# A graph-attention layer and an attention layer in one kernel: load order, the start, and new orders

## The chip, the cores and the metric

One Trainium2 chip, all 8 cores. Each core runs the same program on its eighth of the batch. The time is device microseconds (us) of the slowest core.

## What is computed

The batch has 64 units of 128 rows by 256 features (float32); a core has 8 of them, called units 0 to 7, in pairs (groups) 0 to 3. All cores use the same weights.

```python
def L0(h, W, a, beta, mask):                 # graph attention, one head
    h = h @ W
    s1, s2 = h @ a[:256], h @ a[256:]
    e = leaky_relu(s1[:, :, None] + s2[:, None, :], 0.2) * mask
    att = softmax(e, axis=2)
    return elu(att @ h + beta * h)
def L1(x, w_qkv, w_proj, b, gamma, ln_beta, mask):   # 8 heads of 32
    q, k, v = split(x @ w_qkv)
    p = softmax(where(mask == 0, -inf, q k^T / sqrt(32)))
    o = (p @ v) @ w_proj + b
    return o + (layernorm(o) * gamma + ln_beta)
x = x + L0(relu(layernorm(x)), W, a, beta, adj)
x = x + L1(relu(layernorm(x)), w_qkv, w_proj, b, gamma, ln_beta, adj)
```

## The kernel before, in words

There is no loop over tiles: every engine has its own list of operations for the 8 units, written out by hand, and semaphores tie them together. Tables at the top of the file (`turns(...)`) say at which place of its engine's order each operation of a kind comes, and which PSUM bank (of eight) it uses. An engine takes its list strictly in order, so an operation whose input is late holds up all that stand behind it.

**Loads.** SyncE's queue loads x: unit 0, then the row `a`, unit 1, and pairs 1, 2 and 3 (units 2 and 3, 4 and 5, 6 and 7) as one transfer each, then `w_proj`, the two layer-norm rows and the bias rows. ScalarE's queue loads W (256 KB), the adjacency (64 KB), beta and `w_qkv` (768 KB, rows of 3 KB; x and W have rows of 1 KB).

**First layer, for each unit.** VectorE takes `layer_stats(0, u)`, `layer_moments(0, ...)` and `centred(u)` (z, x less its mean). TensorE turns z (`z_turn(0, u)`), ScalarE applies relu (`h_copy`), TensorE multiplies by W with two more columns, `W a1` and `W a2` (`gat_product`, 258 columns in two fp32 steps of two passes), ScalarE scales by 1/std from GpSimd (`hw_copy`), TensorE turns the s2 column (`s2_turn`), ScalarE makes the scores (`leaky`). Then `e0_masked`, `negate_max_0` (VectorE), `p0_exp` (ScalarE), `inverse_0`, `p0_scale`, `p0_turn`, `p0_t_copy`, `att0` (TensorE), `h_exp`, `elu_low`, `elu_high`.

The two columns `W a1`, `W a2` are made by the kernel: `spread_a` copies the row `a` to all partitions with a matmul of ones into a PSUM bank, and `w_times_a` on VectorE multiplies and sums. `ln_rows` are spread in the same way (`spread_ln`, and `ln_copy` on ScalarE).

**Second layer.** Normalised z is turned (`z_turn(1, u)`), split into a high and a low part (`h_high`, `h_low`), and q, k and v are made for a pair at a time with three products each, high by low, low by high, high by high (`q_product`, `k_product`, `v_product`, 12 matmuls); `w_qkv` is split in the same way by `wq_high` and `wq_low`. Then for each unit `scores`, `maxima`, `p_exp` in halves, `p_turn`, `p_t_copy`, `inv_spread`, `inv_turn`, `inv_copy`, `av`, `normalise`, `proj`, and layer norm with `layer_stats(2, u)`, `centre`, `residual`, `scale_y`, `add_residual` and the store. The last unit's result is finished on VectorE (`result(7)`).

`keep_warm(bank, n)` issues n matmuls on zeros, whose results nobody reads.

Of the kernel before, what the change touches and what calls it, by code (L numbers as in the profile page):

```python
# [14 lines left out]
P = 128  # L15
# [11 lines left out]
WQ_LOW_POOL = turns(2, 0)  # L27
WQ_LOW_DVE = turns(1)
V_ACT = turns(0, 2)
V_DVE = turns(1, 3)  # L30
Q_ACT = turns(0)
Q_DVE = turns(1, 2, 3)
K_ACT = turns(0, 1, 3)
K_DVE = turns(2)
P_T_ACT = turns((0, 1), (1, 1), (3, 0), (2, 1), (6, 1), (6, 0), (7, 0), (7, 1))
P_T_DVE = turns((1, 0), (0, 0), (2, 0), (3, 1), (4, 1), (5, 0), (4, 0), (5, 1))
INV_T_ACT = turns(1, 0, 3, 6, 7)
INV_T_DVE = turns(2, 4, 5)
POOL_RESULTS = turns(1, 0, 4, 3, 2, 5, 6)
DVE_RESULTS = turns(7)  # L40
INV_REP_POOL = turns(0)
INV_REP_DVE = turns(1, 2, 3, 4, 5, 6, 7)
GAT_PRODUCTS = turns(0, 1, 3, 2, 5, 4, 7, 6)
S2_TURNS = turns(0, 1, 3, 2, 5, 4, 6, 7)
P0_TURNS = turns(0, 1, 4, 3, 2, 5, 7, 6)
ATT0S = turns(0, 1, 4, 3, 2, 5, 7, 6)
K_PRODUCTS = turns(0, 1, 2, 3)
V_PRODUCTS = turns(0, 1, 2, 3)
Q_PRODUCTS = turns(0, 1, 2, 3)
SCORES = turns(1, 0, 2, 3, 4, 5, 6, 7)  # L50
P_TURNS = turns((1, 0), (0, 1), (0, 0), (2, 0), (1, 1), (2, 1), (3, 0), (3, 1), (4, 1), (5, 0), (4, 0), (5, 1), (6, 1), (6, 0), (7, 0), (7, 1))
INV_TURNS = turns(1, 0, 2, 3, 4, 5, 6, 7)
AVS = turns(0, 1, 2, 3, 4, 5, 6, 7)
PROJS = turns(1, 0, 2, 3, 4, 5, 6, 7)
HS = turns(0, 1, 3, 2, 4, 5, 7, 6)
HW_COPIES = turns(0, 1, 3, 2, 5, 4, 6, 7)
LEAKYS = turns(0, 1, 3, 2, 5, 4, 6, 7)
P0_EXPS = turns(0, 1, 2, 5, 3, 4, 6, 7)
P0_SCALES = turns(0, 1, 4, 3, 5, 2, 6, 7)
WQ_HIGHS = turns(1, 2, 0)  # L60
H_EXPS = turns(0, 1, 4, 3, 2, 5, 7, 6)
H_HIGHS = turns(0, 1, 3, 2, 5, 4, 6, 7)
# [1300 lines left out]
```

## Time and profile before

| | |
|---|---|
| time, median of 3 runs | 89.02 us (88.89 to 90.81) |
| the profiled execution | 89.7 us |
| span of its slowest core (7) | 87.9 us |
| spans of its eight cores | 85.5 to 87.9 us |
| busy on core 7: PE, DVE, ACT, POOL | 78.2, 66.6, 54.3, 38.8 us |

The profile is of one execution and shows its slowest core. PE is TensorE's matmuls, PEld its weight loads, DVE is VectorE, ACT ScalarE, POOL GpSimd, SP SyncE; a q behind a name is the engine's instruction queue. An engine's busy time counts the whole length of instructions that overlap in its pipeline, so the distance of two starts is less than the length of one.

### The profile page before, as it was taken

The page shows a single profiled execution, that of the slowest core. Times are in us where ns is not written, and L with a number is a line of the kernel's source. Part 1 is how long each engine was busy: PE and PEld are TensorE (multiplying, and loading weights), DVE is VectorE, ACT ScalarE, POOL GpSimd, SP SyncE. Part 2 cuts the span into 40 slices and gives each one's busy share as a digit, 9 for nine tenths or more (in the row PEclk, how much of TensorE's full clock was granted, in tenths as well). Part 3 has the DMA queues.
Part 4 walks back from the last instruction along what each step waited for, and adds up shares of the span by engine and source line. Part 5 has one row for each costly group of instructions (what it writes and reads, how often), then busy time and mean ns, then how long its engine had stood idle before and what let it go on. Part 6 is the DMA issues. An engine that isn't in the chain of part 4 may idle for free.

```text
span 87.9 us, 2026 instructions; the slowest of 8 cores (85.5 to 87.9 us)
## 1 busy us (share of the span) xinstructions
PE 78.2 (89%) x672; PEld 60.1 (68%) x672; DVE 66.6 (76%) x205; ACT 54.3 (62%) x217; POOL 38.8 (44%) x83
## 2 busy tenths in 40 slices
PE   4996539999989999999999999999999999899700
PEld 1234228887636899797989879787897787777400
DVE  5418095787947979879958897699989899977780
ACT  0501306799989994495985949879194572894100
POOL 5420052408491299990010043765302038977860
PEclk9999975999999999999999999999999999999998
DMA  1889920000000000000000000001001000031111
GB/s 22 240 140 286 319 100 0 0 4 0 7 4 0 0 0 0 0 0 0 7 0 4 0 7 0 0 0 63 8 0 63 0 0 7 0 112 67 60 60 60
DMA packets 3238, 3.60 MB, mean 41 GB/s; under 512 B 279, under 2 KB 2971, under 8 KB 3228
## 3 DMA queue, kind: packets, MB, share of 16 engines
q1 hardware_dynamic: 2538, 2.37, 8.9%
q10 hardware_dynamic: 690, 1.11, 4.6%
q8 instruction: 5, 0.08, 0.4%
q14 instruction: 5, 0.04, 0.1%
HBM read 2.43 MB, written 1.05 MB: 40 GB/s over the span
## 4 chain that ended last, share of the span: by engine, by line
PE 71%; DMA 10%; DVE 9%; ACT 2%; issue 2%; SPq 1%; POOLq 1%; POOL 0%
PE bank L311 17%; DMA xs<-in_x_dram 10%; PE bank L343 8%; PE bank L418 8%; PE bank L454 6%; PE bank L435 5%; PE score L410 4%; PE bank L336 4%; PE score L405 3%; PE bank L446 3%; DVE stats L882 3%; PE bank L357 2%; PE bank L451 2%; PE score L311 2%; PE score L357 1%
## 5 line engine op out<-in xcount | busy, mean ns | idle before, releaser
L729 ACT ACTIVATE p<-score,neg_max 128x128 f32<-128x128 f32 x64 | 22.5, 379 | 8.1 <-DVE neg_max L961 8.1
L729 ACT ACTIVATION_READ_ACCUMULATOR p<-score,neg_max 128x1 f32 x64 | 14.0, 218 | 0.0
L1224 POOL TENSOR_TENSOR var_eps<-moments,eps 128x1 f32<-128x1 f32 (+1 forms) x18 | 3.8, 211 | 20.0 <-DVE moments L888 19.9
L961 DVE TENSOR_REDUCE neg_max<-score 128x4 f32<-128x512 f32 x16 | 10.7, 683 | 1.2 <-PE score L410 1.0
L1237 POOL TENSOR_TENSOR rstd<-var_eps,minus_half 128x1 f32<-128x1 f32 (+1 forms) x18 | 11.1, 615 | 1.1
L311 PE MATMUL bank<-h_hi,wq_lo 128*128 128x256 f32 x32 | 9.6, 299 | 0.1
L418 PE MATMUL bank<-ident,p 128*128 128x128 f32 x64 | 9.6, 277 | 0.0
L311 PE MATMUL bank<-h_lo,wq_hi 128*128 128x256 f32 x32 | 9.0, 282 | 0.0
L311 PE MATMUL bank<-h_hi,wq_hi 128*128 128x256 f32 x32 | 9.0, 281 | 0.0
L460 PE MATMUL bank<-warm 128*128 128x512 bf16 x18 | 6.8, 504 | 1.9 <-DVE warm L1009 1.2
L343 PE MATMUL bank<-wx,h 128*128 128x258 f32 x32 | 8.4, 410 | 0.0
L454 PE MATMUL bank<-wp,inv_t 128*128 128x256 f32 x32 | 8.1, 379 | 0.0
L418 PEld LDWEIGHTS bank<-ident,p 128*128 128x128 f32 x64 | 7.3, 140 | 1.1 <-ACT inv_t L741 0.2
L1249 POOL TENSOR_TENSOR xs<-x,lnb_gamma 128x512 f32<-128x512 f32 x4 | 5.1, 1286 | 6.0 <-DVE x L944 5.9
L343 PEld LDWEIGHTS bank<-wx,h 128*128 128x128 f32 x32 | 6.4, 210 | 1.4 <-ACT h L674 0.2
L336 PE MATMUL bank<-ident,z 128*128 128x128 f32 x26 | 5.5, 312 | 1.7 <-DVE z L894 1.7
L1265 POOL TENSOR_TENSOR exp_h<-exp_h,z 128x256 f32<-128x256 f32 x7 | 5.1, 729 | 3.8 <-DVE z L999 3.3
L737 ACT ACTIVATE p_t<-bank 128x512 f32<-128x512 f32 x8 | 4.9, 611 | 3.0 <-PE bank L418 2.9
L311 PEld LDWEIGHTS bank<-h_hi,wq_lo 128*128 128x128 f32 x32 | 6.0, 188 | 0.5 <-DVE h_lo L907 0.3
L882 DVE BATCH_NORM_STATS2 stats<-xs 128x6 f32<-128x256 f32 x8 | 3.2, 418 | 3.9 <-DMA xs<-in_x_dram 3.9
L311 PEld LDWEIGHTS bank<-h_lo,wq_hi 128*128 128x128 f32 x32 | 6.0, 189 | 0.0
L311 PEld LDWEIGHTS bank<-h_hi,wq_hi 128*128 128x128 f32 x32 | 6.0, 188 | 0.0
(117 smaller groups left out, 198.6 us busy)
## 6 DMA issues: line engine op xcount, KB each, us to landing
out_dram<-exp_h SPq DMA_DIRECT2D x8, 128.0 KB, 1.7
xs<-in_x_dram SPq DMA_DIRECT2D x3, 256.0 KB, 9.4
wq<-in_L_gnn_w_qkv_dram ACTq DMA_DIRECT2D x1, 768.0 KB, 9.0
wx<-in_L_gnn_W_dram ACTq DMA_DIRECT2D x1, 256.0 KB, 3.2
xs<-in_x_dram SPq DMA_DIRECT2D x2, 128.0 KB, 3.9
wp<-in_L_gnn_w_proj_dram SPq DMA_DIRECT2D x1, 256.0 KB, 9.8
adj_sb<-in_adj_dram ACTq DMA_DIRECT2D x1, 64.0 KB, 3.3
bias_rows<-in_L_gnn_b_proj_dram SPq DMA_DIRECT2D x2, 1.0 KB
```

The source lines that it names most:

```text
L311: mm = pe.matmul(dst, lhs(i, c), rhs(j, c), start=(n == 0), stop=(n == 3 * C - 1))
L336: mm = pe.transpose(bk[Z_BANK[k][u]][:, c * N:(c + 1) * N], z[u][:, c * P:(c + 1) * P], ident[:, :])
L343: mm = pe.matmul(bk[HW_BANK[u]][:, 0:DS], h[g][:, c, b * N:(b + 1) * N], wx[:, c, :], start=(c == 0), stop=(c == C - 1))
L418: mm = pe.transpose(dst[:, i, :], p[u % NP][:, s * HC + i, :], ident[:, :])
L454: mm = pe.matmul(dst, o_t[u][:, c * N:(c + 1) * N], wp[:, c, :], start=False, stop=(c == C - 1))
L460: pe.matmul(bk[bank][:, :], warm[:, 0:P], warm[:, :], start=True, stop=True)
L729: ins = act.activation(p[u % NP][:, s * HC + j * C + c, :], src[:, j, c, :], ACT.Exp, bias=neg_max[u][:, s, j, c:c + 1], accum_out=sums[u] ...
L882: dve.bn_stats(stats[k][g][:, b, :], src).then_inc(stats_ready[k], 1)
L961: dve.tensor_reduce(neg_max[u][:, s, :, :], score_half(s), AX_X, ALU.max, negate=True).then_inc(max_ready, 1)
L1237: pool.tensor_tensor(rstd[k][g][:, cols], var_eps[k][g][:, cols], minus_half[:, cols], ALU.pow).then_inc(rstd_ready[k], 1)
L1249: pool.tensor_tensor(xs[g][:, :, :], x1[g][:, :, :], lnb_m1.unsqueeze(1).broadcast_to([P, PAIR, D]), ALU.add).then_inc(x1b_ready, 1)
L1265: pool.tensor_tensor(y[u][:, :], y[u][:, :], res[u][:, :], ALU.add).then_inc(pool_out_ready, 1)
```

## The change

1. x pair 3 moves from the end of SyncE's x loads to ScalarE's queue, behind beta and ahead of `w_qkv`.
2. `spread_a` is done in two halves of 256 columns in two banks, the second half of the row first, with one `keep_warm` between; five `keep_warm` matmuls stand ahead instead of eight. `w_times_a` is called once for each half.
3. The first two graph products are `gat_product_without_sums` (256 columns), and `gat_sums` does the two `W a` columns later with four matmuls each.
4. The layer-norm rows are loaded broadcast to 128 partitions, after `w_qkv` has landed; `spread_ln`, `ln_copy` and two clears are gone, and GpSimd takes one from ln_beta (`ln_beta_less_one`).
5. All orders, bank tables and the shares of the engines are new. Among them: GpSimd does all eight `inv_spread` (one before), VectorE five of the `norm` (one before) and two of the `wq_low` (one before), and 16 `keep_warm` stand in TensorE's order instead of 18.

The diff, cut to the start, the loads and the end:

```diff
             load_x_unit(1)
             load_x_pair(1)
             load_x_pair(2)
-            load_x_pair(3)
             sp.dma_start(wp[:, :, :], ...).then_inc(wp_loaded, 16)
             sp.wait_ge(rows_cleared, 1)
-            sp.dma_start(ln_rows[0:1, 0:D], ln_beta...).then_inc(ln_loaded, 16)
-            sp.dma_start(ln_rows[0:1, D:2 * D], ln_gamma...).then_inc(ln_loaded, 16)
...
+            sp.wait_ge(wq_loaded, 16)
+            sp.dma_start(lnb[:, :], ln_beta...broadcast_to([P, D])).then_inc(ln_loaded, 16)
+            sp.dma_start(gamma[:, :], ln_gamma...broadcast_to([P, D])).then_inc(ln_loaded, 16)
...
             act.dma_start(beta_row[:, :], ...).then_inc(beta_loaded, 16)
+            act.dma_start(xs[3][:, :, :], x[3 * PAIR:4 * PAIR, :, :]...).then_inc(x_loaded[4], 16)
             act.dma_start(wq[:, :, :], ...).then_inc(wq_loaded, 16)
```

```diff
# TensorE, the start
-            keep_warm(7, 8)
-            spread_a(7)
+            keep_warm(7, 5)
+            spread_a(1)
+            keep_warm(6, 1)
+            spread_a(0)
+            keep_warm(5, 1)
+            spread_beta()
             pe.wait_ge(pool_const, 1)
-            keep_warm(6, 2)
             z_turn(0, 0)
-            spread_beta(5)
-            pe.wait_ge(wa_ready, 1)
-            pe.wait_ge(wa_ready, 1)
-            keep_warm(7, 4)
-            gat_product(0)
+            pe.wait_ge(wa_ready, 2)
+            keep_warm(7, 3)
+            z_turn(0, 1)
+            gat_product_without_sums(0)
+            gat_product_without_sums(1)
+            pe.wait_ge(wa_ready, 2)
+            gat_sums(0)
+            gat_sums(1)
+            z_turn(0, 2)
             s2_turn(0)
-            z_turn(0, 1)
-            keep_warm(6, 1)
             z_turn(0, 3)
-            pe.wait_ge(leaky_ready, LEAKYS[0])
-            z_turn(0, 2)
-            gat_product(1)
-            pe.wait_ge(h_ready, HS[2])
-            gat_product(3)
+            s2_turn(1)
+            gat_product(2)
...
# VectorE, the start
-            def w_times_a():
+            def w_times_a(i):
                 dve.wait_ge(w_loaded, 16)
-                dve.wait_ge(a_spread, 1)
+                dve.wait_ge(a_spread, i + 1)
...
             centred(0)
-            w_times_a()
-            beta_identity()
-            mask()
+            w_times_a(1)
             layer_stats(0, 1)
+            layer_moments(0, 1)
+            centred(1)
+            w_times_a(0)
             layer_stats(0, 2)
             layer_stats(0, 3)
-            layer_moments(0, 1)
-            centred(1)
+            layer_stats(0, 4)
             layer_moments(0, 2, 3)
-            centred(3)
-            centred(2)
+            layer_stats(0, 6)
+            centred(2)
+            layer_stats(0, 5)
+            layer_moments(0, 4, 5)
+            centred(3)
```

```diff
# TensorE, the end
-            av(6)
-            p_turn(7, 1)
-            pe.wait_ge(o_t_ready, NORMALISED[6])
-            proj(6)
-            pe.wait_ge(p_t_act, P_T_ACT[7, 1])
+            p_turn(7, 1)
+            av(6)
+            pe.wait_ge(y_ready, CENTRES[4])
             inv_turn(7)
             av(7)
+            pe.wait_ge(o_t_ready, NORMALISED[6])
+            proj(6)
             pe.wait_ge(o_t_ready, NORMALISED[7])
             proj(7)
# VectorE, the end
             layer_stats(2, 7)
             layer_moments(2, 7)
+            residual(6)
+            centre(7)
             residual(7)
-            centre(7)
             result(7)
# GpSimd, the end
             inverse_std(2, 6)
+            add_eps(2, 7)
             scale_y(6)
+            inverse_std(2, 7)
             add_residual(6)
-            add_eps(2, 7)
-            inverse_std(2, 7)
# SyncE, the end
             store(5)
+            store(7)
             store(6)
-            store(7)
```

## Rows read from the trace of the kernel before

**Rows 1.** The page, busy time and the span in 40 slices of 2.2 us.
```profile
PE 78.2 (89%) x672; PEld 60.1 (68%) x672; DVE 66.6 (76%) x205; ACT 54.3 (62%) x217; POOL 38.8 (44%) x83
PE   4996539999989999999999999999999999899700
```

**Rows 2.** Span and mean granted TensorE clock, two of the cores.
```profile
core 5: 86.1 us, clock 0.995
core 7: 87.9 us, clock 0.977
```

**Rows 3.** The chain that ended last, core 7: start, us, what.
```profile
2.04 8.94 DMA xs<-in_x_dram
24.20 1.05 PE bank L328 x2
...
84.66 0.59 POOLq L128
```

**Rows 4.** PE in order of time, core 7; in brackets the idle time before and its releaser.
```profile
6.47 0.38 PE L336 MATMUL bank<-ident,z 128*128 128x128 f32 x2
8.72 1.03 PE L343 MATMUL bank<-wx,h 128*128 128x258 f32 x4
12.31 0.69 PE L336 MATMUL bank<-ident,z 128*128 128x128 f32 x2 [1.67 <-DVE z L894]
14.07 2.63 PE L343 MATMUL bank<-wx,h 128*128 128x258 f32 x8
29.39 0.39 PE L311 MATMUL bank<-h_hi,wq_lo 128*128 128x256 f32 x1
35.00 0.60 PE L405 MATMUL score<-mask_add,ident_bf 128*128 128x256 bf16 x4
82.41 0.38 PE L451 MATMUL bank<-bias_parts,pick 128*128 128x256 f32 x1 [0.55 <-DVE inv_t L987]
```

**Rows 5.** The same view of core 5, the second and third graph product.
```profile
12.87 2.01 PE L343 MATMUL bank<-wx,h 128*128 128x258 f32 x8
```

**Rows 6.** DVE in order of time, core 7.
```profile
6.26 0.42 DVE L848 CUSTOM_DVE_ANT_0 a_scratch<-wx,bank 128x256 f32<-128x256 f32 x1 [1.92 <-PE bank L319]
11.01 0.75 DVE L882 BATCH_NORM_STATS2 stats<-xs 128x6 f32<-128x256 f32 x2 [2.62 <-DMA xs<-in_x_dram]
12.44 0.61 DVE L894 TENSOR_SCALAR z<-xs,moments 128x256 f32<-128x256 f32 x2
```

**Rows 7.** The page, issues: KB of one, median us from issue to landing.
```profile
xs<-in_x_dram SPq DMA_DIRECT2D x3, 256.0 KB, 9.4
wq<-in_L_gnn_w_qkv_dram ACTq DMA_DIRECT2D x1, 768.0 KB, 9.0
```

**Rows 8.** DMA queues of core 7 up to 9 us (q10 ScalarE's, q1 SyncE's): packets, MB.
```profile
q10 hardware_dynamic: 647, 1.02, 41.3%
q1 hardware_dynamic: 579, 0.55, 27.9%
```

**Rows 9.** The same up to 10 us.
```profile
q10 hardware_dynamic: 682, 1.10, 40.0%
q1 hardware_dynamic: 855, 0.82, 33.5%
```

**Rows 10.** Stretches of core 7: PE, PEld, DVE, ACT, POOL busy, PEclk, DMA share, GB/s.
```profile
8.00:9.00 1.00, 1.00 (x6) 0.63 (x5) 0.39 (x2) 0.00 (x0) 0.00 (x0) 1.00 0.86 285
12.00:15.00 3.00, 2.69 (x10) 2.19 (x11) 2.04 (x10) 1.45 (x5) 1.66 (x4) 0.52 0.04 14
```

**Rows 11.** ACT in order of time, core 7.
```profile
19.04 0.50 ACT L687 ACTIVATE hw<-bank,rstd 128x258 f32<-128x258 f32 x1
19.40 0.66 ACT L660 ACTIVATE wq_hi<-wq 128x512 fp32r<-128x512 f32 x1
```

**Rows 12.** POOL in order of time, core 7, the end.
```profile
82.89 0.61 POOL L1260 TENSOR_TENSOR exp_h<-exp_h,rstd 128x256 f32<-128x256 f32 x1 [0.24 <-DVE exp_h L992]
83.58 0.72 POOL L1265 TENSOR_TENSOR exp_h<-exp_h,z 128x256 f32<-128x256 f32 x1
```

More of the change, by code:

```diff
@@ L489, in _ @@
[L489 to L490 removed]
+            att0(1)
+            s2_turn(5)
+            gat_product(7)
+            pe.wait_ge(leaky_ready, LEAKYS[5])
+            gat_product(6)
             pe.wait_ge(leaky_ready, LEAKYS[3])
             gat_product(4)
[L493 to L501 removed]
@@ L553, in _ @@
+            pe.wait_ge(p_t_act, P_T_ACT[1, 1])
+            z_turn(1, 5)
+            k_product(1)
             pe.wait_ge(h_hi_ready, H_HIGHS[5])
             pe.wait_ge(h_lo_ready, H_LOWS[5])
-            v_product(1)
-            wait_h1(2)
-            k_product(2)
-            pe.wait_ge(v_dve, V_DVE[1])
+            p_turn(0, 0)
+            inv_turn(1)
             p_turn(0, 1)
-            inv_turn(1)
             wait_qk(1)
-            pe.wait_ge(p_ready, P_EXPS[0, 0])
-            scores(2)
@@ L577, in _ @@
[L577 to L579 removed]
+            z_turn(1, 4)
             av(1)
[L581 to L584 removed]
             pe.wait_ge(pool_const, 3)
@@ L1078, in _ @@
             elu_high(2)
+            p0_t_copy(4)
+            p0_t_copy(5)
+            layer_stats(1, 2)
             layer_stats(1, 3)
-            inverse_0(6, 7)
-            layer_stats(1, 2)
             layer_moments(1, 2, 3)
-            elu_high(4)
+            p0_t_copy(7)
+            p0_t_copy(6)
+            norm(2)
+            elu_low(4)
+            norm(3)
+            elu_high(4)
+            maxima(1, 0)
+            h_low(2)
+            h_low(3)
+            maxima(1, 1)
+            elu_low(5)
@@ L1097, in _ @@
+            bias_low()
+            layer_stats(1, 6)
+            q_copy(1)
+            h_low(5)
+            k_copy(1)
+            inverse(0)
+            inv_copy(1)
+            p_t_copy(0, 1)
+            p_t_copy(0, 0)
+            maxima(3, 1)
+            maxima(3, 0)
+            normalise(0)
             elu_low(7)
+            normalise(1)
             elu_high(7)
+            h_low(4)
             layer_stats(1, 7)
-            inverse(1)
-            p_t_copy(1, 0)
-            h_low(5)
@@ L1123, in _ @@
-            maxima(3, 1)
-            normalise(1)
-            layer_stats(1, 6)
+            residual(0)
             layer_moments(1, 6, 7)
             inverse(3)
-            inv_spread(3)
+            p_t_copy(3, 1)
+            layer_stats(2, 0)
+            layer_moments(2, 0)
+            dve.wait_ge(ln_loaded, 32)
+            centre(0)
+            norm(7)
+            norm(6)
+            maxima(2, 1)
+            p_t_copy(3, 0)
+            h_low(6)
+            maxima(2, 0)
+            inv_copy(3)
@@ L1129, in _ @@
+            k_copy(2)
+            inverse(2)
+            v_copy(2)
+            maxima(4, 1)
+            maxima(4, 0)
+            p_t_copy(2, 0)
+            normalise(3)
             residual(1)
@@ L1301, in _ @@
             add_eps(1, 6, 7)
+            inv_spread(3)
             negate_mean(6, 7)
             inverse_std(1, 6, 7)
-            norm(7)
-            norm(6)
-            add_eps(2, 1)
-            inverse_std(2, 1)
-            scale_y(1)
-            add_residual(1)
             add_eps(2, 0)
```

721 lines of the change are left out of this document (345 added, 376 removed).

## The prediction

> **What bounds the kernel now.** I read the page first, then the cores, the chain, and the engines in order of time. TensorE is busy 78.2 of 87.9 us, and its slices are full from the seventh on but for the last ones [rows 1]. What idle it has lies at the start. So the kernel is a start, then a long run in which TensorE goes from one operation to the next, then a tail.
>
> The start: on core 7 the first graph product begins at 8.72; then TensorE waits 1.67 us until 12.31, for z of unit 1 [rows 4]. VectorE reads units 2 and 3 before it takes the moments of unit 1, and x pair 1 landed only at 2.04 + 8.94 = 10.98 [rows 3], where VectorE had stood for 2.62 us [rows 6]. TensorE's granted clock then fell: 0.52 of full from 12 to 15 us, so mostly the lower level (1.2 of 2.4 GHz), after TensorE had idled those 1.67 us [rows 4, 10]. The price: the two products after it took 2.63 us on core 7, and 2.01 on core 5, which kept its clock and ended 1.8 us sooner [rows 2, 4, 5]. Core 5 was at its second product at 12.87, core 7 at 14.07 [rows 4, 5]. The slowest core is thus the one whose pair 1 came late.
>
> **The change, part by part.** I follow core 7 and compare by work left: at a place where the new kernel has the same products left, how much earlier or later is it?
>
> *Loads.* Up to 9 us ScalarE's queue had moved 647 packets and SyncE's 579, and a us later 682 and 855: once `w_qkv` is nearly through, x gets nearly everything [rows 8, 9]. From 8 to 9 us 285 KB moved [rows 10]. Of the 647, 385 are W, adjacency and beta (320 KB), the others 3 KB each, so the two queues have taken turns at roughly one packet each. SyncE's pair 1 ends at its packet 513, pair 2 at 769 (one per KB of x, one for `a`). Before, 769 lies between 579 and 855, at about 9.7 us, and pair 2 landed at about 2.5 + 9.4 = 11.9 [rows 7 to 9], 2.2 us behind its last packet.
> Now pair 3 goes in 256 packets of 1 KB ahead of those of 3 KB. With turns one for one, pair 1 ends when 513 KB and 513 packets of the other queue (449 KB) have moved, 0.96 MB; pair 3 when 0.64 and 0.58 have, 1.22 MB; pair 2 when 769 KB and 769 packets have, and of these 128 are `w_qkv`'s: 0.77 + 0.32 + 0.26 + 0.38 = 1.73 MB. At 9.0 us 1.57 MB had moved, and the rate is 285 KB/us: last packets at 6.9, 7.8 and 9.6. With 2.0 to 2.2 us more, pair 1 lands at 8.9 (bounds 7.5 and 10.98), pair 3 at 9.9, pair 2 at 11.8 (bounds 9.7, with no lag at all, and 12.3). So pair 1 gains 2 us and pair 2 nothing, since it goes beside `w_qkv` as before.
> A rule of the Trainium skill bears on this ("DMA: Bandwidth & Descriptors", Queues, rings and completion order): an engine's increment of the semaphore waits for all its earlier writes, across queues, so x's landing also waits for `w_qkv` data in flight. That speaks for the change as far as pair 1 goes, and it agrees with the 2.2 us above; pair 2 still lands among `w_qkv`'s writes.
>
> *The a spread.* `w_times_a` of the second half stands first on VectorE and waits for two increments of `a_spread`, which are both halves. It starts as before, at about 6.1 (before 6.26 [rows 6]), as three `keep_warm` less are made up by one between the halves and the wait for the row. The split gives 0 to 0.3 us. Then unit 1's stats, moments and z come in between, so the second half ends at about 8.65 (bounds 8.4 and 9.4) against about 7.7 before (6.26 and four of 0.34 to 0.42 [rows 6]).
>
> *The split products.* TensorE waits for both halves ahead of `keep_warm(7, 3)`, that is ahead of both products "without sums". The split hides nothing, and its eight extra matmuls cost. They have two columns, which no row shows; a transposition of 128 columns starts every 0.11 us (two make the 0.38 of the row at 6.47, with some 0.16 of pipeline behind the last [rows 4]). So 8 x 0.11 = 0.9 us, bounds 0.4 and 1.5. In all: wait until 8.8, warm 0.64, z turn 0.22, two products of 0.86, sums 0.9, end at 12.3 with two units done. Before, only one was done at 9.75.
>
> *The wait that takes the old one's place.* VectorE now has `layer_stats(0, 4)`, which needs pair 2, ahead of the moments of units 2 and 3, and unit 6 ahead of `centred(2)`. From 11.8: stats 0.35, moments 0.25, stats 0.35, z 0.35, ready at 13.2 (before, z of unit 2 came at 13.05, end of the 12.44 row [rows 6]). Behind it on TensorE stand `z_turn(0, 2)`, and behind that `s2_turn(0)` and thus all of unit 0's softmax. TensorE idles 0.9 us there. Laid out by hand with distances of starts (h or exp 0.26, hw_copy 0.36, wq_high 0.52 from 19.04 and 19.40 [rows 11], graph product 0.86), there are further holes of 0.3 to 0.6 us, at product 5, `s2_turn(3)` and `s2_turn(4)`, where ScalarE is late. `k_product(0)` starts at 28.1 (27.6 if pair 2 is at 11.2), before at 29.39 [rows 4]. It then has two `att0` and two p0 turns more ahead of it, 2 x 0.43 + 2 x 0.11 = 1.08. Gain: 29.39 - 28.1 - 1.08 = 0.2 us. In it are the end of `spread_ln`, 1.05 us on the chain [rows 3], and that no clock fall was counted for the new kernel.
>
> *The middle.* After `scores(1)` VectorE has norm, elu and `maxima(1, 0)` ahead of `h_low(2)`, on which `v_product(0)` waits. I get a hole of about 0.7 us where before, from 29.39 on, there was none. The rest I take as full as before. Loss 0.6 (0 to 1). Moved work (`inv_spread` to GpSimd, norms and copies to VectorE) balances within a us on engines that aren't the bound; uncovered, it would be late maxima, 0.3 us or so for each unit.
> The layer-norm rows are asked for after `w_qkv` (11 to 12 us) and needed in the middle of the run: nothing. SyncE has no store to make then.
>
> *The tail.* `proj(6)` now fills the wait of 0.55 us ahead of `proj(7)` [rows 4]. But after the last moments GpSimd has `scale_y(6)`, 0.61, ahead of the root of unit 7 (0.59 on the chain), and VectorE one more residual, which this hides; then `add_residual(6)`, 0.72, and the store of unit 6 stands last [rows 3, 12]. The root is 0.65 later. I take 0.4 for the issue of one store behind the other (0 to 0.6). Loss 0.65 + 0.4 - 0.55 = 0.5 us (-0.5 to 1).
>
> *Sum.* -0.2 + 0.6 + 0.5 = +0.9 us by this arithmetic. A hole that slack elsewhere fills costs less than its length, so I take +0.5. The profiled execution took 89.7, of which 87.9 are span; the median is 89.02. So 89.5.
>
> **Rivals.**
> *Faster: the data come early.* If pair 2 lands by 9.7 (the queues don't take turns one for one, or the lag of 2.2 goes away with `w_qkv`), z of unit 2 is ready before the sums end: the 0.9 us hole goes, and with it half of the following ones (0.5). The middle hole of 0.6 goes too, as VectorE is ahead. And the slowest core is no longer set by a clock fall. 89.5 - 2.0 = 87.5; with sums at 0.4 instead of 0.9, 87.0. For it: core 5's 86.1 with an early pair 1. Against: the order of VectorE. Chance 0.22.
> *Slower: the clock.* TensorE idles from about 6.9 to 8.8 behind `z_turn(0, 0)`, longer than the 1.67 us before core 7's fall, and has several holes from 12 to 24. A fall costs between 0.6 us (the two products) and 1.8 (all that core 7 is behind core 5) [rows 2, 4, 5]; the middle is 1.2. If the slowest core falls twice where I counted none: 89.5 + 2 x 1.2 less what holes absorb (0.8) = 91.1. It decides if the granted clock of the slowest core is under 0.96. Chance 0.2.
> *The loads do nothing.* Pair 1 is as late as before; then `z_turn(0, 1)` isn't touched (unit 1 came by itself), and unit 2 waits for pair 2 anyway. 89.5 to 90. This is inside the forecast.
>
> **Chances.** The forecast and its neighbours 0.58, faster 0.22, slower 0.20. A measurement of this kernel can tell 2% from no change. Under 87.24: 0.22. Over 90.8: 0.2. The range holds the rivals' inner parts: 87.0 to 91.2.
>
> **What would show it.** Right: VectorE's longest DMA wait stands at the stats of unit 4, at 11 to 12 us; TensorE's wait for `wx` ends at about 8.7 with the products behind it; the sums' eight matmuls last about 0.9; TensorE idle before `z_turn(0, 2)`; `k_product(0)` at 28; after the last stats, GpSimd's scale ahead of the root. Wrong: stats of unit 4 before 10 us, `k_product(0)` before 27, or a first dense slice that is free of holes from 9 us on; or a clock line with more than one dip.

## The result, and the profile after

The changed kernel takes 93.80 us (median of four executions, 93.74 to 94.15), the kernel before 89.09 beside it on the same chip: ratio 1.051, 95% interval 1.047 to 1.056. It is slower by 4.7 us, outside the predicted range. (Some executions ran some per cent longer with the cores of one die at a lower clock; ratios and intervals leave them out.) The profiled execution took 93.78 us, of which 92.0 are span. It was 89.7 and 87.9 before, so 4.1 us of the profiled difference lie in the span.

The page of the kernel after, and its cores (answers to [rows 1, 2]):

```profile
span 92.0 us, 2039 instructions; the slowest of 8 cores (90.3 to 92.0 us)
PE 81.1 (88%) x678; PEld 61.7 (67%) x678; DVE 67.7 (74%) x205; ACT 52.4 (57%) x212; POOL 37.8 (41%) x86
PE   4698799999986996999999999999999999999500
PEclk9999999999999999999999999999999999999997
```
```profile
core 3: 90.3 us, clock 0.985
core 7: 92.0 us, clock 0.993
```

Here no core is the exception. The best core of the new kernel is slower than the worst of the old, which had stood at 87.9 [rows 2]. The dense part of the TensorE line starts a slice earlier than before, yet has open places in the slices that begin at 27.6 and 34.5 us. Busy time rose by 2.9 us for almost the same instructions: something ran slower, not only later.

TensorE of core 7 in order of time (answers to [rows 4]):

```profile
4.25 1.19 PE L319 MATMUL bank<-a_row,ones_row 1*128 1x256 f32 x2 [0.75 <-DMA a_row<-in_L_gnn_a_dram]
5.90 1.22 PE L319 MATMUL bank<-a_row,ones_row 1*128 1x256 f32 x2
8.10 0.69 PE L331 MATMUL bank<-ident,z 128*128 128x128 f32 x2
9.75 1.46 PE L467 MATMUL bank<-warm 128*128 128x512 bf16 x3 [0.96 <-DVE wx L852]
11.01 0.63 PE L331 MATMUL bank<-ident,z 128*128 128x128 f32 x2
11.44 4.78 PE L337 MATMUL bank<-wx,h 128*128 128x256 f32 x16
16.07 0.42 PE L331 MATMUL bank<-ident,z 128*128 128x128 f32 x2
17.05 0.70 PE L337 MATMUL bank<-wx,h 128*128 128x258 f32 x2
30.22 0.47 PE L311 MATMUL bank<-h_hi,wq_lo 128*128 128x256 f32 x1
34.38 0.61 PE L412 MATMUL score<-mask_add,ident_bf 128*128 128x256 bf16 x4
36.31 0.44 PE L331 MATMUL bank<-ident,z 128*128 128x128 f32 x2 [0.67 <-DVE z L904]
36.98 0.44 PE L331 MATMUL bank<-ident,z 128*128 128x128 f32 x2 [0.22 <-DVE z L904]
```

The row to look at is the sixth: the two products and their sums, sixteen matmuls, take 4.78 us. Two products took 2.01 on a core that kept its clock [rows 5], and I had given products and sums 2.6 together. The turn of unit 1 ahead of it (11.01, 0.63) took 0.38 in [rows 4]. `k_product(0)` came at 30.22, forecast at 28.1.

The same core's stretches: PE, PEld, DVE, ACT, POOL busy, PEclk, DMA share, GB/s (answers to [rows 10]):

```profile
8.00:12.00 4.00, 3.04 (x10) 1.77 (x11) 2.33 (x11) 0.71 (x2) 0.74 (x2) 1.00 0.70 245
12.00:16.00 4.00, 4.00 (x16) 3.34 (x15) 2.68 (x12) 0.33 (x2) 2.05 (x4) 1.00 0.29 64
```

The granted clock reads 1.00 in both. By the durations TensorE began the products at half rate, which is the lower level of 1.2 GHz: the three warm matmuls ahead of them took 1.46 us, and take 0.82 at full rate (experiment 3). It rose within the sixteen, since the row behind them has 0.42 for two turns that took 0.63 ahead of them. At the start of this span the clock line can't be trusted; the length of a matmul of known shape can.

VectorE of core 7 (answers to [rows 6]), and GpSimd beside its fifth row:

```profile
7.28 0.42 DVE L852 CUSTOM_DVE_ANT_0 a_scratch<-wx,bank 128x256 f32<-128x256 f32 x1 [2.72 <-PE bank L319]
9.27 0.41 DVE L852 CUSTOM_DVE_ANT_0 a_scratch<-wx,bank 128x256 f32<-128x256 f32 x1
12.04 0.43 DVE L886 BATCH_NORM_STATS2 stats<-xs 128x6 f32<-128x256 f32 x1 [1.64 <-DMA xs<-in_x_dram]
12.84 0.34 DVE L898 TENSOR_SCALAR z<-xs,moments 128x256 f32<-128x256 f32 x1
34.91 1.35 DVE L904 TENSOR_SCALAR z<-x,neg_mean,rstd 128x256 f32<-128x256 f32 x1 [0.48 <-POOL rstd L1247]
36.52 0.40 DVE L904 TENSOR_SCALAR z<-x,neg_mean,rstd 128x256 f32<-128x256 f32 x1
```
```profile
34.84 1.26 POOL L1222 TENSOR_TENSOR wq_lo<-wq,wq_hi 128x512 fp32r<-128x512 f32 x1
87.29 0.61 POOL L1270 TENSOR_TENSOR exp_h<-exp_h,rstd 128x256 f32<-128x256 f32 x1
87.86 0.55 POOL L1247 TENSOR_TENSOR rstd<-var_eps,minus_half 128x1 f32<-128x1 f32 x1
88.38 0.72 POOL L1275 TENSOR_TENSOR exp_h<-exp_h,z 128x256 f32<-128x256 f32 x1
```

Column 1 of W a starts at 7.28, a us after [rows 6], behind both halves of the spread (the second ends at 7.1); so `wx` is whole at 9.7, not at 8.7. The wait for pair 2 stands where I had put it, at 12.04, and z of unit 2 is ready at 13.2, as forecast. But then TensorE was still busy with the slow products until 16.1, so that z lay idle for three us.

The sum by work left, core 7: at `k_product(0)` the new kernel is 0.8 us later and has two `att0` and two p0 turns more to do (1.1 us): 1.9 lost. From there to `scores(0)` it takes 11.54 against 10.62 and does 12 matmuls of the q, k and v products (0.12 us each) less and four matmuls of `att0` (0.21 us each) more: 1.5 to 1.7 lost. From `scores(0)` (41.76, before 40.01) to the end it takes 50.24 against 47.9, of which 1.65 are 14 matmuls of the q, k and v products that the kernel before had done by then: 0.6 to 0.7 lost. Together 4.1.

One relation helps with all that follows: in the changed kernel the span is the start of the third graph product plus 74.9 to 75.1 us on every core (92.0 - 17.05 on core 7; 90.3 - 15.41 on core 3). A us at the start is a us at the end.

### The profile page after: what moved, and what is told of

It reads as the page before. It is cut to its first block, busy times and chain, and to the rows that moved or that the text cites. A ratio compares the mean times of both kernels' runs of the same rounds, so it can differ in the third digit from the quotient of the medians.

```text
span 92.0 us, 2039 instructions; the slowest of 8 cores (90.3 to 92.0 us)
## 1 busy us (share of the span) xinstructions
PE 81.1 (88%) x678; PEld 61.7 (67%) x678; DVE 67.7 (74%) x205; ACT 52.4 (57%) x212; POOL 37.8 (41%) x86
## 3 DMA queue, kind: packets, MB, share of 16 engines
HBM read 2.69 MB, written 1.05 MB: 41 GB/s over the span
## 4 chain that ended last, share of the span: by engine, by line
PE 59%; ACT 11%; DVE 9%; POOL 8%; issue 5%; DMA 3%; SPq 0%; POOLq 0%; DVEq 0%
PE bank L311 16%; PE bank L425 8%; PE score L417 5%; PE bank L337 5%; PE bank L461 5%; PE score L412 4%; PE bank L442 4%; DMA a_row<-in_L_gnn_a_dram 3%; ACT hw L697 3%; PE bank L467 3%; POOL rstd L1247 3%; PE bank L319 3%; PE bank L453 2%; ACT e L701 2%; PE bank L331 2%
## 5 line engine op out<-in xcount | busy, mean ns | idle before, releaser
L1259 POOL TENSOR_TENSOR xs<-x,lnb_m 128x512 f32<-128x512 f32 x4 | 5.1, 1279 | 12.3 <-DVE x L948 12.3
L337 PE MATMUL bank<-wx,h 128*128 128x258 f32 (+2 forms) x36 | 9.9, 424 | 0.0
L1264 POOL COPY inv_rep<-inv_sum 128x256 f32<-128x256 f32 x8 | 3.2, 396 | 13.6 <-DVE inv_sum L975 13.4
L337 PEld LDWEIGHTS bank<-wx,h 128*128 128x128 f32 x36 | 7.6, 241 | 1.7 <-ACT h L684 0.2
L311 PE MATMUL bank<-h_hi,wq_lo 128*128 128x256 f32 x28 | 8.5, 304 | 0.0
L311 PE MATMUL bank<-h_lo,wq_hi 128*128 128x256 f32 x28 | 7.9, 282 | 0.0
L467 PEld LDWEIGHTS bank<-warm 128*128 128x128 bf16 x16 | 1.5, 114 | 6.5 <-issue 2.4
L417 PE MATMUL score<-k,q 32*128 32x128 f32 x128 | 5.8, 296 | 0.0
L461 PEld LDWEIGHTS bank<-wp,inv_t 128*128 128x128 f32 x32 | 5.5, 190 | 0.4
L971 DVE COPY p_t<-bank 128x512 f32<-128x512 f32 x8 | 5.4, 681 | 0.3 <-PE bank L425 0.2
```

What stands on the lines that cost most here:

```text
L311: mm = pe.matmul(dst, lhs(i, c), rhs(j, c), start=(n == 0), stop=(n == 3 * C - 1))
L337: mm = pe.matmul(bk[HW_BANK[u]][:, first:last], h[g][:, c, b * N:(b + 1) * N], wx[:, c, first:last], start=(c == 0), stop=(c == C - 1))
L417: mm = pe.matmul(bk[j][:, c * N:(c + 1) * N], q[g][rows, c, tok], k[g][rows, c, tok], start=False, stop=True, skip_group_check=True)
L461: mm = pe.matmul(dst, o_t[u][:, c * N:(c + 1) * N], wp[:, c, :], start=False, stop=(c == C - 1))
L467: pe.matmul(bk[bank][:, :], warm[:, 0:P], warm[:, :], start=True, stop=True)
L971: dve.tensor_copy(p_t[u % NP][:, s * HC:(s + 1) * HC, :], heads(bk[PT_BANK[u, s]])[:, :, :]).then_inc(p_t_dve, 1)
```

## The experiments

Eighteen kernels; the time of each stands against runs of the kernel before on the same chip. In brackets the 95% interval of the ratio; for the changed kernel it is 1.047 to 1.056. Gains over the changed kernel are differences from its 93.80 us. "Third product" is the start of the third graph product.

**1. Is a cold TensorE at the start dear by itself?** The kernel before with five warm matmuls:
```
-            keep_warm(7, 8)
+            keep_warm(7, 5)
```


> The kernel before with five keep_warm matmuls ahead of spread_a instead of eight, and nothing else changed. Theory A (the loss of 4.7 us is mostly that TensorE works at its lower clock until about 15 us, since too little is issued ahead of the first wait): all cores get through the start at half speed as in the changed kernel; on core 7 of the kernel before the first graph product took 1.03 us for four matmuls, here 1.7 to 2.0, and the kernel takes 90.5 to 91.5 us. Theory B (orders and waits of the changed kernel, above all the stats of unit 4 ahead of the moments of units 2 and 3): no change, 88.8 to 89.4 us, as the row a is waited for anyway.


Measured 89.04 us, ratio 0.999 (0.996 to 1.002). All eight cores ran the spread of `a` at half rate (2.04 us; 1.39 on core 7 before), and cores 1, 4 and 7 the whole first product too. Core 7, whose mean granted clock reads 1.000:
```profile
9.27 1.93 PE L343 MATMUL bank<-wx,h 128*128 128x258 f32 x4
12.82 2.01 PE L343 MATMUL bank<-wx,h 128*128 128x258 f32 x8
```
1.93 instead of 1.03 [rows 4], and nothing lost: the next product waited for pair 1 anyhow. The low rate costs only where TensorE is what is waited for. The kernel before shows the same: its cores 0, 1 and 5 ran the spread in 2.04 to 2.07 us, with eight warm matmuls ahead of it, and ended 1.5 to 1.8 us ahead of core 7. So a cold start explains no loss in the old order; what it costs in the new one the next experiments show.

**2. The changed kernel with eight.**
```
-            keep_warm(7, 5)
+            keep_warm(7, 8)
```


> The changed kernel with eight keep_warm matmuls ahead of the first half of the spread instead of five. Theory A: the clock rises at about 5 us on most cores as before, the 16 matmuls of the first two products take 2.6 us instead of 4.8 and the kernel takes 91 to 92 us. Theory B: no change or 0.5 us slower (93.8 to 94.3), as the spread starts later by what is added.


Measured 94.30, 1.058 (1.055 to 1.061), half a us slower. The sixteen matmuls still took 3.16 to 4.81 us. On five cores TensorE reached the full rate in the spreads and was back at half behind the wait for `wx` of 1.25 to 1.63 us; on cores 1, 3 and 4 it hadn't risen at all. And the spreads come later.

**3. Eight, and four more ahead of the wait.**
```
+            keep_warm(7, 8)      # for (7, 5)
             z_turn(0, 0)
+            keep_warm(3, 4)
             pe.wait_ge(wa_ready, 2)
```


> The changed kernel with eight keep_warm matmuls at the start and four more between z_turn(0, 0) and the wait for the W a columns, so that TensorE has no gap of 1 us ahead of the first products. Theory A (the lower clock through the first two products costs 2 us, and single gaps keep it low): the 16 matmuls take 2.6 to 3.3 us on most cores, gat_product(2) starts at 14.5 to 15.5 instead of 15.4 to 17.05, and the kernel takes 91.5 to 92.8 us. Theory C (the clock stays low whatever is filled in, and the start only moves): 93.8 to 94.8.


Measured 93.46, 1.051 (1.045 to 1.057). On seven of eight cores the sixteen matmuls were at the full rate. Core 4:
```profile
8.76 0.82 PE L467 MATMUL bank<-warm 128*128 128x512 bf16 x3 [0.76 <-DVE wx L853]
9.64 2.68 PE L337 MATMUL bank<-wx,h 128*128 128x256 f32 x16
13.16 1.14 PE L337 MATMUL bank<-wx,h 128*128 128x258 f32 x4
```
2.68 where they were up to 4.78, third product at 13.16 and a span of 88.0 = 13.16 + 74.8. But the slowest core decides, and that is core 6 (91.6), the one that had the low rate from the head on, into the products:
```profile
12.49 3.31 PE L337 MATMUL bank<-wx,h 128*128 128x256 f32 x16
```
Its third product came at 16.64. Next is core 1 (91.3), where the products ended at 12.8 with the full rate, and then:
```profile
13.83 0.44 PE L331 MATMUL bank<-ident,z 128*128 128x128 f32 x2 [0.88 <-DVE z L899]
16.75 3.00 PE L337 MATMUL bank<-wx,h 128*128 128x258 f32 x8
```
The wait for z of unit 2 that I had forecast, 0.88 us, and a fall behind it (3.00 for eight matmuls that take 2.01). The full rate uncovers that wait, on four of the seven cores (0.19 to 0.88 us). On core 3 (91.1) the warm matmuls and spreads ahead of the products were at the low rate too.

**4. The loads alone, both ways.** The kernel before with pair 3 on ScalarE's queue, and the changed one with it back on SyncE's:
```
             load_x_pair(2)
-            load_x_pair(3)
...
+            act.dma_start(xs[3][:, :, :], x[3 * PAIR:4 * PAIR, :, :].rearrange("b n d -> n b d")).then_inc(x_loaded[4], 16)
             act.dma_start(wq
```


> The kernel before with one part of the change alone: x pair 3 on ScalarE's queue ahead of w_qkv. Pair 1 lands 1 to 1.5 us sooner (as in the changed kernel, where it landed at 9.64 against 10.98), so the wait of VectorE ahead of the stats of unit 2 shrinks from 2.62 us to about 1.3. If the start sets the time: 88.0 us (87.4 to 88.6). If the load order is what costs: over 89.6.

> The changed kernel with x pair 3 back as the last of SyncE's x loads. Theory A: pair 3 then lands at about 12.5, after which the stats of unit 6, ahead of z of unit 2 on VectorE, end at 12.9, and z of unit 2 at 13.3; TensorE is busy until 15 to 16 anyway: 93.6 to 94.1 us. If the new load order is what costs in this kernel: under 93.2.


Before with the new loads: 89.12, 0.999 (0.995 to 1.002). After with the old loads: 94.38, 1.061 (1.055 to 1.067), 0.6 us worse than the changed kernel, and each of its runs (94.20 and up) above each of that one's. The loads are no part of the loss; in the new order they help.

**5. VectorE's order.** Moments and z of units 2 and 3 ahead of the statistics of 4 and 6:
```
-            layer_stats(0, 4)
             layer_moments(0, 2, 3)
-            layer_stats(0, 6)
             centred(2)
-            layer_stats(0, 5)
-            layer_moments(0, 4, 5)
             centred(3)
+            layer_stats(0, 4)
+            layer_stats(0, 6)
+            layer_stats(0, 5)
+            layer_moments(0, 4, 5)
```


> The changed kernel with the moments and z of units 2 and 3 ahead of the stats of units 4 and 6 on VectorE. Theory B: z of unit 2 is ready at 10.9 instead of 13.2 us, and the time falls by 1 to 2 us, to 92 to 93. Theory A: TensorE is busy with the first products until 16 us anyway, so nothing changes: 93.5 to 94.1 us.


Measured 94.27, 1.058 (1.055 to 1.060): no gain, rather half a us lost, more than either theory had; why is open. The wait that I had made the bound of the start isn't one, because the slow products cover it.

**6. The first wait for `wx` taken out**, its warm matmuls put in its place in another bank, so that only the sums wait:
```
             z_turn(0, 0)
-            pe.wait_ge(wa_ready, 2)
-            keep_warm(7, 3)
+            keep_warm(3, 3)
```


> The changed kernel with the first of the two waits for the W a columns taken out (the warm matmuls behind it write bank 3), so that the two products without sums really run ahead of the columns. Theory A: they run at the lower clock, but from 9.2 instead of 11.4 us on core 7; only the sums (1.2 us at that clock) stand behind the columns, and gat_product(2) starts when z of units 2 and 3 is there, at 14 to 14.5 us: 91.2 to 92.3 us. Theory B (the late z of unit 2 sets the start): no more than 0.5 us of gain, 93.3 or more.


Measured 92.67, 1.041 (1.031 to 1.050): 1.1 us better. (The intervals touch, but the times behind them, 92.5 to 92.8, all lie below the lowest of the changed kernel, 93.74.) The products start a us earlier (10.46 on core 7), still at half rate to begin with (2.87 to 4.32 for the sixteen, 4.25 on core 7). So it wasn't the wait of 0.96 us that held the clock down.

**7. No split products**, plain `gat_product(0)` and `(1)`:
```
-            gat_product_without_sums(0)
-            gat_product_without_sums(1)
-            pe.wait_ge(wa_ready, 2)
-            gat_sums(0)
-            gat_sums(1)
+            gat_product(0)
+            gat_product(1)
```


> The changed kernel with plain products of 258 columns for units 0 and 1 behind the wait for the W a columns, in place of the split ones. The eight extra matmuls of two columns go. Theory A with the sums as a cost of their own: at the lower clock they are 1.15 us, so gat_product(2) starts 1.1 us sooner on every core, and the kernel takes 92.6 to 92.9 us. Rival (z of units 2 and 3 would be late instead): under 0.4 us of gain, 93.4 or more.


Measured 92.94, 1.042 (1.034 to 1.051): 0.9 us better, again with intervals that touch and times (92.8 to 93.0) that don't. The sums cost the kernel the 0.9 us of the forecast, which had them at the full rate; at the low one they were expected to take 1.15.

**8. GpSimd's wq work away from `norm(2)`**:
```
             x1_beta(0)
+            wq_low(2)
             x1_beta(1)
             ...
             inverse_std(1, 2, 3)
-            wq_low(2)
```
(and `wq_high(2)` ahead of `p0_exp(5)`)


> The changed kernel with wq_high(2) and wq_low(2) earlier, so that GpSimd's 1.28 us subtraction doesn't run beside VectorE's norm(2). Theory D (norm(2), 1.35 us against 0.41 for the others, is held up by the SBUF port that the two engines share, and this costs a us in the stretch from scores(1) to scores(0), 7.4 us): norm(2) takes 0.4, the stretch takes 6.4 to 6.8, and the kernel 93.0 to 93.4 us, less if wq_low(0) on VectorE is held up instead. Rival (the stretch is set by ScalarE and the order, not by that norm): the stretch stays at 7.2 to 7.4 and the time at 93.8.


Measured 93.36, 1.052 (1.043 to 1.060). The stretch did what was asked. VectorE, core 7:
```profile
34.99 0.41 DVE L904 TENSOR_SCALAR z<-x,neg_mean,rstd 128x256 f32<-128x256 f32 x1 [0.49 <-POOL rstd L1247]
35.65 0.41 DVE L904 TENSOR_SCALAR z<-x,neg_mean,rstd 128x256 f32<-128x256 f32 x1
```
0.41 instead of 1.35, and from `scores(1)` to `scores(0)` 6.44 instead of 7.38 us. But `wq_low(2)` now stood beside `wq_low(0)`, the same on VectorE:
```profile
29.54 1.59 DVE L867 TENSOR_TENSOR wq_lo<-wq,wq_hi 128x512 fp32r<-128x512 f32 x1
```
```profile
29.31 1.28 POOL L1222 TENSOR_TENSOR wq_lo<-wq,wq_hi 128x512 fp32r<-128x512 f32 x1 [0.91 <-ACT wq_hi L674]
```
1.59 instead of 0.68 (29.84 of the changed kernel). From `k_product(0)` to `scores(1)` it took 4.5 instead of 4.15. The mechanism is shown, and moved elsewhere; a gain in time (0.44 by the medians) is not shown, as the intervals lie on each other.

**9. Several at once**: eight warm matmuls, no first wait with five in its place, 8, and the tail's order of 14 below.
```
-            pe.wait_ge(wa_ready, 2)
-            keep_warm(7, 3)
+            keep_warm(3, 5)
```


> The changed kernel with four mends: eight keep_warm at the start, no wait for the columns ahead of the split products and five warm matmuls before them, wq_high(2) and wq_low(2) earlier, and GpSimd's root of unit 7 ahead of the scaling of unit 6. If the costs are apart and add up: start -1.5, port -0.5, tail -0.3, so 91.2 to 91.8 us; still slower than the kernel before, by what the new orders cost in the stretch behind the graph products. If one cover hides the others: over 92.3.


Measured 92.18, 1.034 (1.023 to 1.045), between the two forecasts. Core 2 was at full rate, third product at 12.62, span 86.3. Cores 3 to 7 went into the products at half rate (3.31 to 3.70 for the sixteen, spans of 90.0 to 90.3). The wait for the `a` row doesn't tell them apart: core 5 had stood 0.35 us for it behind the eight warm matmuls, cores 3, 4, 6 and 7 not at all, nor had core 2; and core 0, which had stood 0.42 us, ran its spreads at the full rate.

**10. The ln rows alone**, in the kernel before: loaded spread to all partitions, no `spread_ln` on TensorE.
```
-            pe.wait_ge(pool_const, 3)
-            spread_ln(7)
```


> The kernel before with part 4 of the change alone (layer-norm rows loaded broadcast behind w_qkv; no spread_ln and ln_copy). spread_ln is 1.05 us on the chain, in a stretch where TensorE has hardly a gap: 88.0 to 88.3 us if TensorE is the bound there. If the stretch is bound by ScalarE and VectorE (the place is 1.3 us before a wait of 0.42 us on ScalarE): 88.6 to 89.1.


Measured 88.99, 0.997 (0.993 to 1.001). From the second product to `scores(1)` it took 20.0 to 20.1 us instead of 20.3 (cores whose rate did not fall). The 1.05 us of `spread_ln` on the chain [rows 3] were worth 0.2 to 0.3 there, and no change in the time is excluded.

**11. Unit 1 taken at once**, in the kernel before with 4 and 10: its moments and z ahead of the statistics of units 2 and 3, its product ahead of the turn of 3.
```
             layer_stats(0, 1)
+            layer_moments(0, 1)
+            centred(1)
             layer_stats(0, 2)
             layer_stats(0, 3)
-            layer_moments(0, 1)
-            centred(1)
```


> The kernel before with parts 1 and 4 of the change, and unit 1 taken at once: its moments and z ahead of the stats of units 2 and 3 on VectorE, and its z turn and graph product behind those of unit 0 on TensorE. TensorE then has 0.87 us less to do when pair 1 lands, and no gap of over 1.5 us, so the clock shouldn't fall: 86.8 to 87.6 us. If the time is set behind the graph products by another engine: 88.0 to 88.6.


Measured 90.52, 1.015 (1.007 to 1.024): slower. The second product came early (11.29 us on core 5) and the third 2.3 us behind it; what follows needs unit 3 as well, and `scores(0)` came at 38.05 on that core (38.19 before). An early unit 1 alone buys nothing. The time is that of cores 2 and 6 (88.6 each), which had the low rate up to the end of the first product (1.93 us); cores 5 and 7, at the full rate, ended at 86.2. With the next product close behind the first, the low rate at the head costs, where in the old order it did not.

**12. Each half waits for its own.** In the changed kernel the second half of `a` is spread first, but the product with it waits for the count of both.
```
             def w_times_a(i):
-                dve.wait_ge(a_spread, i + 1)
+                dve.wait_ge(a_spread, 2 - i)
```


> The changed kernel with each half of the product with W waiting for its own half of the spread. In the changed kernel both waited for the second half, which ends at 7.2 us on core 7 although the first half is there at 5.4. Theory A, the start is a chain through the W a columns and the sums behind them: column 1 is taken from about 5.5 us, the columns are ready near 8 to 8.5 instead of 9.7, the third graph product starts 1 to 1.5 us earlier than 17.05 (15.5 to 16 on core 7) and the span follows it one for one: 92.3 to 92.9 us. Theory B, the gap that the wait leaves is only moved and VectorE's z of unit 2, behind pair 2's landing at 12.0 us, takes the place of the columns: 93.4 to 93.8, the third product not before 16.5.


Measured 92.75, 1.038 (1.034 to 1.042): 1.05 us better, by one line. VectorE and TensorE of core 7:
```profile
5.15 0.42 DVE L852 CUSTOM_DVE_ANT_0 a_scratch<-wx,bank 128x256 f32<-128x256 f32 x1 [1.18 <-PE bank L319]
7.51 0.41 DVE L852 CUSTOM_DVE_ANT_0 a_scratch<-wx,bank 128x256 f32<-128x256 f32 x1
```
```profile
9.85 2.95 PE L337 MATMUL bank<-wx,h 128*128 128x256 f32 x16
13.64 1.14 PE L337 MATMUL bank<-wx,h 128*128 128x258 f32 x4
```
Columns whole at 7.9 and no wait of TensorE. The `a` row also landed 0.4 us earlier here; from its spread to the products it took 6.0 us instead of 7.2. The slowest core is core 2, products at 11.07, 4.22 us long, third product at 16.12, span 91.1 = 16.12 + 75.0.

**13. Both, 12 and 5.**


> The same, and the moments and z of units 2 and 3 ahead of the statistics of units 4 and 6 on VectorE. Where z of unit 2 is what the third product waits for after the columns came forward, this gives another 0.3 to 0.5 us over the run with the split wait alone; where the sixteen matmuls at the lower clock (4.8 us on core 7) end last, nothing (within 0.2).


Measured 92.94, 1.039 (1.035 to 1.043): nothing on top. With the products at the lower level z of unit 2 isn't what is waited for.

**14. GpSimd's order at the end.**
```
-            scale_y(6)
             inverse_std(2, 7)
+            scale_y(6)
             add_residual(6)
```


> The changed kernel with GpSimd's inverse deviation of unit 7 ahead of the scaling of unit 6's residual. The chain at the end waits 0.33 us for GpSimd's inverse deviation. If that is on the path: 0.3 to 0.5 us faster than the changed kernel (93.3 to 93.5). If the last addition of unit 6 then ends last in its place: no change (93.6 to 93.9).


Measured 93.48, 1.047 (1.042 to 1.051). 0.3 us better by the medians, as forecast for it, but intervals and runs overlap: not proven.

**15. The mends together**: 12, 6, 8 and 14.


> The changed kernel with all mends that looked useful: each half waits for its own, the first wait for the columns ahead of the graph products replaced by three matmuls that keep TensorE running, GpSimd's wq work away from norm(2), and GpSimd's order at the end. If start (about 2 us), port (up to 0.9) and end (0.3) add up: 90.6 to 91.4 us. If the gains overlap, as they did before (92.2 with the first wait gone, port and end order): 92 to 92.5. None of the theories has it below the kernel before.


Measured 91.35, 1.023 (1.019 to 1.027): they add up to 2.45 us, half of the loss. Its cores and core 7's stretches on both sides of `scores(0)`:
```profile
core 2: 87.9 us, clock 0.990
core 7: 89.3 us, clock 0.983
```
```profile
0.00:39.48 39.48, 34.98 (x188) 24.38 (x188) 27.98 (x110) 24.22 (x82) 15.73 (x40) 1.00 0.29 69
39.48:85.00 45.52, 44.45 (x492) 36.24 (x490) 37.82 (x94) 28.30 (x130) 20.48 (x44) 1.00 0.05 18
```
`scores(0)` is 0.5 us earlier than before (39.48 against 40.01), and from there on it takes 1.9 more (49.8 against 47.9), in which TensorE is busy all but throughout. It has 98 matmuls of the q, k and v products left where the kernel before had 84, and 14 of them are 1.65 us. So the order of the middle mostly defers work; the start is still what it lacks: in the kernel before, cores 0, 1, 3, 5 and 6 were at `scores(0)` at 37.5 to 38.5 with those matmuls done. The third product of the mended kernel starts at 13.9 to 15.5, behind sixteen matmuls of 3.10 to 4.17 us.

**16. The parts that cost nothing, together**: the kernel before with 1, 4 and 10.


> The kernel before with those parts of the change that cost nothing alone: pair 3 on the second load queue, the ln rows loaded spread to all partitions behind wq without a spread on TensorE, five warm matmuls instead of eight. Alone they were 0.999, 0.997 and 0.999 of the kernel before. If they are independent the sum is 88.6 us (ratio 0.995); if they overlap, no change; if the ln rows' broadcast collides with the loads in their new order, up to 1.01.


Measured 89.00 against 89.24, five rounds, 0.997 (0.994 to 0.999): a quarter of a us better than the kernel before; no version did better. These parts cost nothing in the old orders, so the loss comes with the rest: the order of the start, the split products and the new orders.

**17. Every mend, and eight warm matmuls**: 15 with the order of 5, `keep_warm(7, 8)` at the head and five in place of the wait.


> The changed kernel with eight warm matmuls at the head and all mends: each half waits for its own, no first wait for the columns (five warm matmuls there), VectorE's moments and z of units 2 and 3 ahead of the statistics of 4 and 6, GpSimd's wq work away from norm(2), GpSimd's order at the end. Theory A, the start is set by the rate: where TensorE is at full rate by the first product (sixteen matmuls in 2.7 us) the third product starts at 12.6 to 13.5 and the span is 86 to 87.5, and where the a row's wait leaves it at the lower level (3.3 to 4.2 us) the span is 89 to 90; the slowest core is of the second kind, so 91.5 to 92.3 us. Theory B, columns that come early enough make the rate unimportant: 90.0 to 91.0 us, below the run with the mends and five warm matmuls (91.35). On cores at full rate the wait for z of unit 2 (0.8 us in the run with the mends, core 7) should be under 0.5 us with VectorE's order mended.


Measured 92.03, 1.031 (1.025 to 1.037). The cores fall apart in two kinds, much as the first theory has it. Cores 4 and 7, spans, then each one's products:
```profile
core 4: 86.7 us, clock 0.981
core 7: 90.3 us, clock 0.993
```
```profile
8.58 2.68 PE L337 MATMUL bank<-wx,h 128*128 128x256 f32 x16
```
```profile
11.81 3.76 PE L337 MATMUL bank<-wx,h 128*128 128x256 f32 x16
```
Six cores did the products at the full rate. Cores 3, 4 and 6 of them have 86.7 to 87.0; cores 1 and 7, at half rate from the head on, 89.8 and 90.3. The program is the same, so the rate of the start is worth 3 us where the data are early. The other three waited 1.10 to 1.68 us for the next z, behind x that landed later: cores 0 and 2 have 88.2 and 87.8, and core 5, which fell to the low rate behind that wait (mean clock 0.966), 89.9. The time is that of the slowest kind. And even the best cores only come near to those of the kernel before (85.5 to 86.4 but for the three late ones).

## Why the prediction was wrong, point by point

- **The start, at the wrong rate.** I costed it from durations of the kernel before, where TensorE was at full rate on core 7 by its first product, behind fourteen warm matmuls: warm 0.64, products 0.86 each, sums 0.9, end at 12.3. The next operation started at 16.07 on core 7. Of these 3.8 us (0.9 of them the forecast gave to the wait behind the sums) 0.95 are the later columns, 0.6 the three warm matmuls (1.26 to the next start), 0.2 the z turn and 2.0 the sixteen (4.63 to the next start). Experiments: the sixteen take 2.68 against up to 4.78 (3), and on whole cores the rate is worth 3 us (17). I had named the clock as a rival, with 0.2 and 91.1 us. It names the right engine and the right level of the clock, but I looked for a *fall* after the wait for `wx`; what happened is that TensorE had not risen by the products. The sign I gave for it, a mean granted clock under 0.96, could not show it: core 7 reads 0.993. The old trace could have warned me. I took core 5 for the core that kept its clock; it had run the head at the low rate, its four warm matmuls in 1.76 us where core 7 took 1.02, and reached the full rate only by its first product:
```profile
8.62 1.76 PE L460 MATMUL bank<-warm 128*128 128x512 bf16 x4
```

  Of the 4.7 us the mends of 15 take away 2.45, with the low rate left as it was. That the rate accounts for most of the rest is read from the cores of 17; no run had all its cores at the full rate.
- **"It starts as before, at about 6.1."** 7.28. The product with the half that is spread first waits for both spreads, as I had seen, but each took 1.2 us at the low rate (0.69 at the full one, 3) with a warm one between. I had allowed a gain of 0 to 0.3; it was a loss of one. The wait for both, where one would do, costs 1.05 us of the time (12).
- **The wait that takes the old one's place.** Placed rightly (pair 2 at 12.0, z of unit 2 at 13.2) and of no effect in the changed kernel (5, 13), since the slow products cover it. At full rate it is there, up to 0.88 us against 0.9 forecast (3): the two costs hide each other and don't add up.
- **The loads.** Pair 2's landing was right: 12.0, forecast 11.8, with some luck. By 9.0 us SyncE's queue had moved 0.79 MB, which is all of x up to pair 2, so its last packet went about 3.0 us ahead of the landing, and not at 9.6 with 2.0 to 2.2 behind it: two errors that cancel. (The count of packets was read wrongly too: 385 and 262 of 3 KB would be 1.13 MB where [rows 8] has 1.02, so some 35 of them carry next to nothing.) Pair 1 was there by 9.64, when VectorE took unit 2 without a wait; forecast 8.9. `w_qkv` landed at about 12.8. The rule of the Trainium skill that the prediction cites ("DMA: Bandwidth & Descriptors", Queues, rings and completion order) fits the longer distance: an increment waits for all earlier writes of its DMA engine.
- **`spread_ln` on the chain, 1.05 us.** Credited in full through the layout by hand; worth 0.3 at most (10). That the stretch behind it waits on ScalarE, so that TensorE's time there was cover, is argued and not tested; the trace of before has one such wait close behind it, 0.42 us for ScalarE, until 26.25. A piece on the chain is an upper bound for its removal.
- **`k_product(0)`, gain 0.2.** A loss of 1.9 by work left, the sum of the above.
- **The middle, loss 0.6.** 1.5 to 1.7. What I hadn't looked at is GpSimd beside VectorE: norm(2) took 1.35 us instead of 0.41 beside `wq_low(2)`, and TensorE waited 0.67 + 0.22 us for it and the next (8 took that away: 7.38 to 6.44). For the remaining 0.6 to 0.8 there is no test.
- **The tail, loss 0.5.** 0.6 to 0.7 for all behind `scores(0)`; the scale stands ahead of the root as the text had it (87.29, 87.86), worth 0.3 by the medians, not proven (14).
- **The rest.** "A hole that slack elsewhere fills costs less" took 0.4 off; here a core whose third product starts a us later ends a us later.

The Trainium skill bears on the norm's row ("SBUF — State Buffer", Who interferes with whom): a VectorE `tensor_scalar` in a mode of two ports and a GpSimd instruction exclude each other for the whole of the one that came first, and a VectorE instruction with two SBUF inputs contends with a GpSimd instruction that reads SBUF. The trace agrees in the main: the norm began 0.07 us behind `wq_low(2)` and ended at 36.26, 0.16 us behind GpSimd's end at 36.10, where alone it takes 0.40.

## What to carry to other kernels

Cost the first matmuls at the rate that they will have, from what TensorE has run up to then in the *new* order; a row of the old trace carries its own warm-up with it, and other cores of the same trace may have run it at the other rate. Where a pair of things is produced in the reverse order, look at which count each consumer waits for. And a reordering has to be priced by work left at a fixed place: an early start that only defers matmuls comes back at the end, one for one.

## What the runs showed of the hardware

- **The granted clock can read 1.00 while TensorE runs at half rate.** In 12 to 16 us of core 7 (after) it reads 1.00, and in experiment 1 a whole core reads 1.000 although its first product took 1.93 us for 1.03. Warm matmuls of 512 columns started 0.43 us apart at the low rate, 0.22 at the full one (1.46 and 0.82 for three).
- **What TensorE did before matters, not only the last wait.** Full rate after a wait of 0.76 us with eight large warm matmuls at the head, one behind each spread and four more (3, core 4); half rate without any wait after the `a` rows (6, 12), and after a wait of 1.63 with eight at the head and no such four (2, core 7).
- **With five warm matmuls at the head every core ran both spreads at the low rate (1.2 us each); with eight the cores differ.** In 2, 3, 9 and 17 twenty of 32 cores ran the second spread at the full rate (0.69) and twelve didn't, and eleven of the twenty rose within the first spread (0.76 to 1.06 us). A wait for the `a` row doesn't sort them: nine of the twelve had none, and five of the twenty had stood 0.25 to 1.03 us. What decides, no run here tells.
- **GpSimd and VectorE in SBUF.** Two more rows on core 7 besides the norm: the masked maximum of unit 5 1.10 us instead of 0.28, beside `x1_beta(0)`, and the last result 0.94 instead of 0.49 in the kernel before, beside `add_residual(6)`:
```profile
27.74 1.10 DVE L918 CUSTOM_DVE_ANT_0 e<-e,adj_sb 128x128 f32<-128x128 f32 x1
28.77 0.28 DVE L918 CUSTOM_DVE_ANT_0 e<-e,adj_sb 128x128 f32<-128x128 f32 x1
88.44 0.94 DVE L1010 SCALAR_TENSOR_TENSOR exp_h<-exp_h,rstd,z 128x256 f32<-128x256 f32 x1 [0.33 <-POOL rstd L1247]
```
```profile
27.42 1.27 POOL L1259 TENSOR_TENSOR xs<-x,lnb_m 128x512 f32<-128x512 f32 x1
```
The first of them is on the chain that ended last, with 1.02 us, and TensorE waited 0.77 us behind it for VectorE's p_t copy (29.32). For each pair that a new order brings together, rows like these give the price.
